# Masks added by VectorE, experts 0 and 1 split by GpSimd, an earlier first chunk, and a difference moved to VectorE, in a four-layer transformer kernel

### What is the reference?

```python
# layer 0 opens with LayerNorm(x); attention masked to its diagonal, so value and output weights are one product
sa = v @ sa_out_w.T + sa_out_b
# cross attention over 77 context positions, 16 heads, in layers 1 to 3
scores = where(mask == 0, -1e9, qh @ kh.T / sqrt(d))        # layer 1, "replace"
scores = qh @ kh.T + bias                                   # layer 2, "bias"
att = where(context_mask == 0, -inf, qh @ kh.T / sqrt(d))   # layer 3, "keep"
# layers 1 and 2: all 8 experts (256 -> 1024 -> 256) for every token, weighted by top 4 or top 2
y = sum_e weight[e] * (act(x @ w1[e] + b1[e]) @ w2[e])
# layer 3: feed-forward, its GELU linear between steps of 1/4, values rounded to 1/256
h = low + (position in the step) * (gelu at upper end - gelu at lower end)
```

### Which lines change?

In layers c and d the mask or bias is no longer added by extra matmuls through the identity, but by one VectorE instruction per unit from PSUM to SBUF; the copy of the turned probabilities, before shared by ScalarE and VectorE there, is ScalarE's alone. Expert 0 of both expert layers is multiplied in three fp32r products like the others, and GpSimd splits the weights of experts 0 and 1 as soon as they have landed, ahead of the expert stage. VectorE splits the tokens before expert 0 instead of during it. In the first block the first chunk of x is scaled before the second is measured, the weights "v" are sent before the second chunk, and the product of these weights stands before the second chunk's turn. In layer 3's network VectorE takes GpSimd's difference, and the GELU table is loaded after the first unit's copies instead of before them.

```diff
@@ -242,7 +237,7 @@
     LAG = 2
-    low_heads = 8 if adjust == "replace" else 4
+    low_heads = 4 if by_chunks else 8
     value_banks = 1 if by_chunks else 2
...
@@ -319,18 +314,12 @@
             if n >= 2:
-                pe.wait_ge(s_sub, n - 1)
+                pe.wait_ge(adjusted if adjust else s_sub, n - 1)
             for j in range(nj):
                 to = m.ps[:, 2 * (n % 2) + j, 0:4 * S2]
-                added = adjust in ("keep", "bias")
                 mm = pe.matmul(to, qT[:, fb, i * P:(i + 1) * P], k_diag[:, fb, h:h + 4, :].rearrange("p h s -> p (h s)"),
-                               start=True, stop=not added)
-                if adjust == "keep":
-                    mm = pe.matmul(to, m.ident[:, :], low[:, :, :].rearrange("p h s -> p (h s)"), start=False, stop=True)
-                if adjust == "bias":
-                    head = hv * part + 4 * j
-                    mm = pe.matmul(to, m.ident[:, :], bias_t[:, i, head:head + 4, :].rearrange("p h s -> p (h s)"), start=False, stop=True)
+                               start=True, stop=True)
             mm.then_inc(s_full, 1)
...
@@ -485,7 +472,8 @@
             dve.wait_ge(adj, 2)
-            dve.tensor_scalar(low[:, :, :], keep[:, :].unsqueeze(1).broadcast_to([P, 4, S2]), -1.0, BIG, ALU.add, ALU.mult).then_inc(adj, 1)
+            dve.tensor_scalar(low[:, :], keep[:, :], -1.0, BIG, ALU.add, ALU.mult).then_inc(adj, 1)
+            dve.wait_ge(adj, 3)
         if adjust == "replace":
@@ -512,8 +500,14 @@
             if adjust == "replace":
-                dve.tensor_tensor(s4, source, cap[:, i:i + 1, :].unsqueeze(1).broadcast_to([P, nj, 4, S2]), ALU.min).then_inc(replaced, 1)
-                dve.wait_ge(replaced, n + 1)
+                dve.tensor_tensor(s4, source, cap[:, i:i + 1, :].unsqueeze(1).broadcast_to([P, nj, 4, S2]), ALU.min).then_inc(adjusted, 1)
+            if adjust == "keep":
+                dve.tensor_tensor(s4, source, low[:, :].unsqueeze(1).unsqueeze(1).broadcast_to([P, nj, 4, S2]), ALU.add).then_inc(adjusted, 1)
+            if adjust == "bias":
+                head = hv * (n % nr)
+                dve.tensor_tensor(s4, source, by_bank(bias_t[:, i, head:head + hv, :]), ALU.add).then_inc(adjusted, 1)
+            if adjust:
+                dve.wait_ge(adjusted, n + 1)
                 source = s4
...
@@ -701,20 +695,21 @@
         turn0(0)
-        turn0(1)
         wsv, wso = m.weight(pe, "v", "wsv"), m.weight(pe, "v", "wso")
         mm.then_inc(sv_full, 1)
+        columns_ready(pe)
         for k in range(KD):
         pe.matmul(m.ps[:, 7, 0:D], m.ones[0:1, 0:P], m.row_bso[:, :], start=False, stop=True).then_inc(sv_full, 1)
+        turn0(1)
+        product1(0)
         turn0(2)
+        product1(1)
         turn0(3)
-        product1(0)
-        product1(1)
         pe.wait_ge(bias_evac, 1)
@@ -862,17 +857,18 @@
         n0.factor(act, 0)
+        evac0(0)
         n0.factor(act, 1)
-        evac0(0)
-        evac0(1)
         n0.factor(act, 2)
-        n0.factor(act, 3)
         act.wait_ge(sv_full, 1)
         act.activation(w[:, :, :], m.ps[:, 6, :].rearrange("p (i d) -> p i d", i=KD), ACT.Copy).then_inc(sv_evac, 1)
+        evac0(1)
+        n0.factor(act, 3)
         evac0(2)
+        n1.factor(act, 0)
         evac0(3)
-        n1.factor(act, 0)
         n1.factor(act, 1)
+        columns_ready(act)
         xa.context_scalar(act)
@@ -1002,12 +998,12 @@
         measure0(0)
+        scale0(0)
         measure0(1)
-        scale0(0)
         scale0(1)
         measure0(2)
+        scale0(2)
         measure0(3)
-        scale0(2)
         scale0(3)
...
@@ -1432,20 +1428,18 @@
     names = ["w1_high", "w2_high", "w1_split", "w2_split", "src_high", "src_split", "h_full", "h_raw", "h_high",
-             "h_split", "y_step", "y_evac", "shifts", "shifted", "w2_last"]
+             "h_split", "y_step", "y_evac", "shifts", "shifted", "w2_last", "ahead1", "ahead2"]
     first = NETS.index((name, 0))
     (w1_high, w2_high, w1_split, w2_split, src_high, src_split, h_full, h_raw, h_high,
-     h_split, y_step, y_evac, shifts, shifted, w2_last) = r.semaphores(name, names)
+     h_split, y_step, y_evac, shifts, shifted, w2_last, ahead1, ahead2) = r.semaphores(name, names)
-    split = range(1, n_exp)
-    slots = 2
+    slots = AHEAD = 2
     xh, xl = sb("xh", [P, KD, TB], F32R), sb("xl", [P, KD, TB], F32R)
     w2h, w2l = sb("w2h", [P, slots, NF, D], F32R), sb("w2l", [P, slots, NF, D], F32R)
-    whole = room[1][:, 0:RING * TB].rearrange("p (r q) -> p r q", r=RING)
     hh, hl = sb("hh", [P, RING, TB], F32R), sb("hl", [P, RING, TB], F32R)
...
@@ -1486,43 +1473,28 @@
             at_f = slice(f * P, (f + 1) * P)
-            if e == 0 and f == 0:
-                src_ready(pe, TB)
-                m.landed(pe, first)
-            if e >= 1 and f == 0:
+            if J == 0:
                 pe.wait_ge(src_split, 1)
-                pe.wait_ge(w1_split, PIECES * (nth(e) + 1))
+            if f == 0:
+                pe.wait_ge(w1_split, PIECES * (e + 1))
             if J >= RING:
-                pe.wait_ge(h_raw, min(J - RING + 1, NF))
-            if J - RING >= NF:
-                pe.wait_ge(h_split, J - RING + 1 - NF)
+                pe.wait_ge(h_split, J - RING + 1)
+            s = e % slots
             for k in range(KD):
-                if e == 0:
-                    mm = pe.matmul(m.ps[:, f % RING, 0:TB], raw1(0)[:, k, at_f], src[:, k, :], start=k == 0, stop=k == KD - 1)
-                else:
-                    s = nth(e) % slots
-                    mm = three(m.ps[:, f % RING, 0:TB], w1h[:, s, k, at_f], w1l[:, s, k, at_f], xh[:, k, :], xl[:, k, :], k == 0, k == KD - 1)
+                mm = three(m.ps[:, f % RING, 0:TB], w1h[:, s, k, at_f], w1l[:, s, k, at_f], xh[:, k, :], xl[:, k, :], k == 0, k == KD - 1)
             mm.then_inc(h_full, 1)
         def out_of(e, f):
-            if e == 0:
-                pe.wait_ge(h_raw, f + 1)
-            else:
-                pe.wait_ge(h_split, (e - 1) * NF + f + 1)
+            pe.wait_ge(h_split, e * NF + f + 1)
             if f == 0:
-                if e >= 1:
-                    pe.wait_ge(w2_split, PIECES * (nth(e) + 1))
+                pe.wait_ge(w2_split, PIECES * (e + 1))
                 if e >= 2:
                     pe.wait_ge(y_evac, TC * (e - 1))
+            s = e % slots
             for i in range(TC):
                 at_i = slice(i * P, (i + 1) * P)
-                to = m.ps[:, 4 + e % 2, i * D:(i + 1) * D]
-                start = f == 0 and i == 0
-                if e == 0:
-                    mm = pe.matmul(to, whole[:, f % RING, at_i], raw2(0)[:, f, :], start=start, stop=f == NF - 1, skip_group_check=True)
-                else:
-                    s = nth(e) % slots
-                    mm = three(to, hh[:, f % RING, at_i], hl[:, f % RING, at_i], w2h[:, s, f, :], w2l[:, s, f, :], start, f == NF - 1)
+                mm = three(m.ps[:, 4 + e % 2, i * D:(i + 1) * D], hh[:, f % RING, at_i], hl[:, f % RING, at_i], w2h[:, s, f, :], w2l[:, s, f, :],
+                           f == 0 and i == 0, f == NF - 1)
             mm.then_inc(y_step, 1)
...
@@ -1559,14 +1531,13 @@
         def high_of(e, f):
-            s = nth(e) % slots
+            s = e % slots
             if f == 0:
                 m.landed(act, first + e)
-                if nth(e) >= slots:
-                    act.wait_ge(h_full, free_for(e))
+                act.wait_ge(h_full, free_for(e))
             for q in ((0, 1), (2,), (3,))[f] if f < 3 else ():
                 act.activation(piece1(w1h[:, s], q), piece1(raw1(e), q), ACT.Copy).then_inc(w1_high, 1)
-            if f == 3 and nth(e) >= slots:
+            if f == 3:
                 act.wait_ge(y_step, free_for(e))
@@ -1576,41 +1547,49 @@
                     routing.gates.scalar(act)
-                if J == NF + 6 and rows is not None:
+                if J == 6 and rows is not None:
                     routing.turn.scalar(act)
                 full = m.ps[:, f % RING, 0:TB]
-                if e == 0:
-                    if f >= RING:
-                        act.wait_ge(y_step, f - RING + 1)
-                    act.activation(whole[:, f % RING, :], full, func, bias=bias).then_inc(h_raw, 1)
-                else:
-                    if J - NF >= RING:
-                        act.wait_ge(y_step, J - RING + 1)
-                    act.activation(hh[:, f % RING, :], full, func, bias=bias).then_inc(h_high, 1)
-                    act.activation(full, full, func, bias=bias).then_inc(h_raw, 1)
+                if J >= RING:
+                    act.wait_ge(y_step, J - RING + 1)
+                act.activation(hh[:, f % RING, :], full, func, bias=bias).then_inc(h_high, 1)
+                act.activation(full, full, func, bias=bias).then_inc(h_raw, 1)
                 if J == gates_at and not logits_first:
                     routing.gates.scalar(act)
-                if e + 1 < n_exp:
```

(122 more changed lines are left out.)

1 line of the change is left out of this document (removed).

### What does the profiler show before the change?

How to read it: one execution, slowest core, us unless ns; L and a number is a source line. 1 busy time by engine, 2 the same in 40 slices (tenths; PEclk the granted TensorE clock), 3 DMA queues, 4 the chain that set the end, 5 groups by cost and what they waited for, 6 DMA issues and landing times. The chain is left out here.

```text
span 594.2 us, 12003 instructions; the slowest of 8 cores (583.3 to 594.2 us)
## 1 busy us (share of the span) xinstructions
PE 564.6 (95%) x4564; PEld 463.2 (78%) x4564; DVE 383.4 (65%) x827; ACT 353.1 (59%) x760; POOL 66.7 (11%) x75
## 2 busy tenths in 40 slices
PE   6999899999999999798999999999998999999986
PEld 5777799986644444586789999997888999997764
DVE  4678646568899995106466688745455778745566
ACT  3455666742567768443556777643558788853460
POOL 0485454301000000000000000000000000000020
PEclk8999999999999999799999899999998999999997
DMA  8883100007820000019615865442006646100000
GB/s 217 266 247 102 43 1 2 2 21 249 260 86 1 2 2 2 0 48 318 180 40 161 269 214 208 143 145 88 2 0 202 225 152 226 50 2 1 2 0 18
DMA packets 44230, 62.31 MB, mean 105 GB/s; under 512 B 7727, under 2 KB 37260, under 8 KB 43982
## 3 DMA queue, kind: packets, MB, share of 16 engines
q1 hardware_dynamic: 44174, 61.56, 32.7%
HBM read 57.83 MB, written 5.03 MB: 106 GB/s over the span
## 5 line engine op out<-in xcount | busy, mean ns | idle before, releaser
L2169 DVE TENSOR_REDUCE self_mp<-ps 128x1 f32<-128x512 f32 x128 | 81.3, 685 | 5.6 <-PE ps L2036 2.9
L1640 DVE TENSOR_TENSOR f_hl<-ps,f_hh 128x256 fp32r<-128x256 f32 x112 | 47.5, 424 | 53.9 <-ACT ps L1592 47.6
L2141 ACT ACTIVATE self_pr<-ps 128x1024 f32<-128x1024 f32 x64 | 65.4, 1025 | 26.2 <-PE ps L2102 26.2
L1482 PE MATMUL ps<-f_xh,f_w1h 128*128 128x256 f32 x224 | 65.8, 294 | 0.0
L1482 PE MATMUL ps<-f_w2h,f_hh 128*128 128x256 f32 x224 | 64.8, 289 | 0.0
L1484 PE MATMUL ps<-f_xh,f_w1l 128*128 128x256 f32 x224 | 64.6, 288 | 0.0
L1483 PE MATMUL ps<-f_xl,f_w1h 128*128 128x256 f32 x224 | 64.6, 288 | 0.0
L1483 PE MATMUL ps<-f_w2l,f_hh 128*128 128x256 f32 x224 | 64.5, 288 | 0.0
L1484 PE MATMUL ps<-f_w2h,f_hl 128*128 128x256 f32 x224 | 64.4, 287 | 0.0
L1482 PEld LDWEIGHTS ps<-f_xh,f_w1h 128*128 128x128 f32 x224 | 44.2, 197 | 0.5 <-issue 0.3
L1483 PEld LDWEIGHTS ps<-f_xl,f_w1h 128*128 128x128 f32 x224 | 44.3, 198 | 0.2
(11 more groups left out here) (381 smaller groups left out, 1280.0 us busy)
## 6 DMA issues: line engine op xcount, KB each, us to landing
raw<-in_f_w SPq DMA_DIRECT2D x38, 1024.0 KB, 9.1
raw<-in_fa_w SPq DMA_DIRECT2D x2, 1024.0 KB, 12.8
self_kk<-self_keys SPq DMA_DIRECT2D x1, 2048.0 KB, 13.8
bias_table<-bias_by_offset SPq DMA_DIRECT2D x2, 616.0 KB, 8.4
x_tok<-in_x_rows SPq DMA_DIRECT2D x4, 256.0 KB, 6.3
square_a_sb<-in_square_a SPq DMA_DIRECT2D x1, 1024.0 KB, 8.6
rows_a<-in_rows_a SPq DMA_DIRECT2D x1, 1024.0 KB, 12.1
square_slots<-in_square_s SPq DMA_DIRECT2D x1, 1024.0 KB, 13.6
```

The lines of the kernel that those rows point to most:

```text
L1482: pe.matmul(out, st_h, mv_h, start=first, stop=False, skip_group_check=True)
L1640: dve.tensor_tensor(hl[:, f % RING, :], full, hh[:, f % RING, :].bitcast(F32), ALU.subtract).then_inc(h_split, 1)
L2141: act.activation(pr[:, step // 2 % 2, :, heads[0]:heads[0] + 2, :].rearrange("p k h q -> p h k q"), m.ps[:, 2 * (step % 2):2 * (step % 2) ...
L2169: dve.tensor_reduce(mp[:, g % 2, i, j, half:half + 1], source, AX, ALU.max).then_inc(misc_free, 1)
```

### What were the times without the change?

| what | value |
|---|---|
| time before, three runs | 601.75 us median (601.55 to 602.07) |
| the profiled execution | 596.35 us, its slowest core's span 594.2 us |
| busy on that core (core 4) | TensorE 564.6 us (95%), VectorE 383.4, ScalarE 353.1, GpSimd 66.7 |
| mean granted TensorE clock, cores 0 to 3 and 4 to 7 | 0.985 to 0.997 and 0.970 to 0.979 |
| granted clock 310 to 330 us, 330 to 350 us, 580 to 594 us | 0.90, 0.89, 0.76 |
| TensorE in 350 to 370 us (fp32r experts, clock 1.00) | 20.00 us busy, 169 matmuls |
| first block: factors of the first chunk of x done; its scaling starts; first product L693 starts | 6.03 us; 8.61 us; 16.65 us |
| layer b: region starts; first product of expert 0 | 268.3 us; 299.55 us |
| layer c: region starts; first product of expert 0 | 399.2 us; 430.97 us |
| GpSimd on 128x512 float32: rounding copy L1135, subtraction L1137 | 0.61 us, 1.27 us |
| VectorE: scores less cap L515, maximum L518, subtraction L520 (128x616) | 0.80 us each |
| VectorE's copy of turned probabilities L532 (77x512), layers c and d | 0.68 us |

### What happened to the run time?

Faster: a run takes 1.4% less time than it did.

| | before | after |
|---|---|---|
| median of the timed runs | 601.7 us (601.55 to 602.07) | 593.36 us (591.44 to 593.88) |
| ratio after to before | | 0.9856, 95% interval 0.9842 to 0.9871 |
| profiled execution | 596.35 us, span 594.2 us | 593.88 us, span 592.1 us |
| mean granted clock, cores 0 to 3 | 0.985 to 0.997 | 0.958 to 0.973 |
| mean granted clock, cores 4 to 7 | 0.970 to 0.979 | 0.971 to 0.979 |

The kernel became 8.3 us faster. The two profiled executions differ by only 2.5 us. In the one of before the four cores of one die never show a granted clock of 0.81; in the one of after all eight cores do, in the expert stages. So whole spans of these two profiles can't be subtracted from each other. Stages outside the experts can, if the shortest of the eight cores is taken in each.

The account below looks back on a forecast made before the run. TensorE was taken to bound the expert stages, the engines in turn the attentions, VectorE the last network, and data landing the first 20 us. Terms -1.5 - 2.5 - 3.3 + 4.5 - 1.5 - 0.5 = -4.8 us gave 597.0 us, range 592.5 to 601.0.

Parts of the forecast that it names:

- the attentions c and d: Attentions of layers c and d: with masks on VectorE they get the shape of b, 13.24 against 14.89 us, 1.65 us off each.
- the last network: Layer 3's network: three blocked VectorE instructions get back about 1.05 us each, four differences add 2.7 us; 0.5 us off with the tail.
- the step that failed: Expert stages: expert 0 in fp32r products instead of float32 takes 1.5 us off in layer b and 2.5 in c.
- The fp32r expert 0: Expert 0 of layers b and c: 96 fp32r matmuls take 11.4 us where 32 float32 products take 13.8 us.
- the start: Start of expert 0: tokens split first, first activation in three steps; about 1 us in b, hidden in c by router's hidden product.
- VectorE against GpSimd: Attentions b and c: VectorE instructions wait about 0.4 us on average beside GpSimd's splitting; 2 us lost in b, 2.5 in c.
- The first block: Start of kernel: first chunk scaled 2.5 us sooner, weight product about 1.2 us sooner; 1.5 us off at the end.
- The slower side: Attentions and clock: full 1.27 us waits for some ten instructions per attention, and earlier 0.90 clock; about 606 us, chance 0.09.

### Why was the prediction right in direction and too small in size?

The prediction was 597.0 us (592.5 to 601.0) against 593.36 measured: the right direction and inside the range, with -4.8 us forecast where -8.3 us came. That the stages at full clock add up to nearly the forecast (-4.95 us, below) is luck in part: several of its terms were too large, and their errors offset each other.

**The main cause** is the attentions c and d. With their mask or bias added by VectorE instead of by extra matmuls, and nothing else changed, the kernel took 586.36 us beside 592.38 on the same chip (ratio 0.9912, 0.9878 to 0.9946), the largest part by itself. The stages show 1.68 and 1.69 us of it on every core. The rest of the measured 5.2 us is within its interval (-3.2 to -7.2 us); part of it may be in how often the clock fell, as the last network took 25.4 us on all eight cores of that profile, and 26.2 us on average in the profile of before. The prediction had 1.65 us per attention, from the shape of attention b, which already worked in this way. That step held to 0.04 us. In the whole change attention d kept its 1.7 us, and attention c lost 2.3 us again to what is told below.

**The second cause was missed, and it is the step that failed.** The prediction took 2.5 us off layer c's expert stage, because three fp32r products are shorter than a float32 one, and 1.5 us off layer b's. At full clock, with the expert part alone on the kernel before, the trace shows 2.8 and 0.76 us, but in layer c mostly not for that reason, so that the size came out near 2.5 us is luck. The change also moves the router's gates from expert 1 to expert 0. In expert 1 ScalarE had to load two tables (1.28 us each) while it also split the next expert's weights, and TensorE ran dry for 1.9 us: 15.1 us where the later experts took 11.5. Moving only the gates, with float32 and the old splitting kept, shortened that stage from 100.89 to 98.84 us and the kernel from 592.38 to 588.05. The run moves the gates as a whole, so the share of the table loads in it is read from the trace and was not tested by itself. About 0.7 of the 2.8 us are left for the fp32r products and the splitting ahead. Behind the wait the clock also fell to half on 10 of 24 cores, which made the stage 1.5 us longer there, and on none of 40 with the gates moved. The diff held that line, and the prediction's sum had no term for it. The Trainium skill's page "ScalarE: Activation LUTs", section "What ACT_TABLE_LOAD costs", gives about 1283 ns for a table load and about 2.66 us for each switch, a drain included. The trace agrees with the first figure (1.28 us); a drain does not show in it, as the load starts 0.02 us behind the activation before it and the next activation 0.01 us behind the load.

**The fp32r expert 0 itself was oversized.** From its first product to the start of its last second product expert 0 went from 15.3 to 14.6 us in layer b and from 16.0 to 15.6 in layer c at full clock, 0.7 and 0.4 us. The pace was as predicted (0.12 us per matmul), but the start costs more than the 1 us granted: with 96 matmuls of expert 0 and 12 of expert 1 in this stretch, 108 x 0.12 = 13.0 us would be work, so 1.6 us in b and 2.6 us in c are waits. The activation's three steps and the table loads lie in them; their shares were not measured. The prediction had the start hidden in c, and it was not.

**VectorE against GpSimd** was about right in size in c and too large in b, and wrong in where it acts. The prediction had 2.0 us in attention b and 2.5 in c, with each maximum's subtraction, each k_diag product and each norm's scaling waiting 0.4 us on average. With the expert part alone b took 0.96 us more on its shortest core (1.24 as the mean of eight) and c 2.20 more. In both, part of this is the split of the tokens, which now stands between the norm and expert 0's first product: when the tokens were ready the delay was 0.32 us in b and 1.47 in c, and the other 0.64 and 0.73 us came in the split. Its two instructions took 0.42 and 0.69 us in the kernel before, 0.52 and 0.98 beside GpSimd in b, and 1.15 and 0.98 to 1.10 in c. The subtractions mostly waited 0.1 us (0.90 to 0.92 in place of 0.80), and only the first one in b took up to 1.70 us on some cores. In c the k_diag product and the norms' scalings waited. VectorE in attention b, then VectorE and GpSimd in attention c, slowest core of after:

```profile
276.73 1.61 DVE L514 TENSOR_TENSOR xb_sc<-xb_sc,xb_mx 128x616 f32<-128x616 f32 x1
279.91 0.90 DVE L514 TENSOR_TENSOR xb_sc<-xb_sc,xb_mx 128x616 f32<-128x616 f32 x1
...
404.17 2.99 DVE L487 TENSOR_TENSOR xc_k_diag<-xc_kT,head_rows 128x616 f32<-128x616 f32 x2
...
404.80 1.70 POOL L1571 TENSOR_TENSOR f_w1l<-raw,f_w1h 128x512 fp32r<-128x512 f32 x1
...
429.46 1.06 DVE L583 TENSOR_SCALAR normed_c<-x,after_c_mv,after_c_rs 128x256 f32<-128x256 f32 x1 [0.60 <-ACT after_c_rs L577]
431.47 1.15 DVE L1612 CAST f_xh<-n 128x512 fp32r<-128x512 f32 x1 [0.95 <-ACT n L1240]
432.65 0.98 DVE L1614 TENSOR_TENSOR f_xl<-n,f_xh 128x512 fp32r<-128x512 f32 x1
```

and the k_diag product without GpSimd beside it, in the kernel with the masks alone:

```profile
395.03 1.50 DVE L492 TENSOR_TENSOR xc_k_diag<-xc_kT,head_rows 128x616 f32<-128x616 f32 x2
```

Two products take 2.99 us beside the splitting and 1.50 without; a scaling takes 1.06 in place of 0.41. GpSimd waits as well: its subtraction of 1.27 us took 1.70. The Trainium skill's page "GPSIMD Engine Reference", section "Key points", says that GpSimd shares its SBUF interfaces with VectorE and contends with VectorE's instructions in a two-port mode or with two SBUF inputs. By that rule the k_diag product and the maximum's subtraction can be hit, and not the instructions with one input from PSUM or the maximum; the trace agrees: in attention c of after the additions from PSUM took 0.78 to 0.80 us and the maxima 0.80 us beside the splitting, as without it.

**The first block** gave 1.1 us with its new order as the only change (1.5 predicted), and **the last network** 0.15 us of stage length on the shortest core (0.5 predicted): three blocked instructions of VectorE are gone, but four differences of 0.68 us have come to the engine that sets the pace there.

**The slower side** that the prediction named had two conditions. VectorE did not lose a full subtraction each time. The prediction put this side at about 606 us, which does not follow from its own terms: ten waits of 1.27 us in each of two attentions are 25 us in place of 4.5, and that gives 618 us. The lower clock of 0.81 was a matter of the chip and of the stretch: in layer c it came in expert 2 or later with the whole change, and already in experts 0 and 1 where expert 0 stayed in plain float32 and GpSimd split nothing (stage c 100.38 against 102.79 us, means of eight cores). So the new expert part did not bring the low clock on earlier; it put it off. The Trainium skill, page "TensorE: Matmul & The Clock Gate", section "Seeing it yourself", describes a limit of 13/16 of the clock for a whole die once three of its cores run dense matmuls, held while the load lasts. The trace agrees in the value of 0.81 and in that all four cores of a die show it or none. It differs in that on one chip no core of four profiles showed it under this load, and in that where it came it did not last: at most 60 of the 102 us of layer b's experts.

**What stays open:** by stages at full clock the change is worth 1.1 (first region) + 0.76 + 2.8 (experts b, c) + 1.7 (attention d) + 0.15 (last network) - 0.96 - 0.6 (attentions b, c) = 4.95 us. Measured were 8.3 us, and 7.4 us when the whole change ran again beside the kernel before on another chip. The fall of the clock to half in expert 1 of layer c (1.5 us where it happens) is gone after the change, and in the last network a fall that lengthens the stage by 1.5 to 2.2 us was seen on 3 of 24 cores with the new code and on 11 of 40 with the old; both may belong in the gap. So may the clock as a whole: on the other chip the mean granted clock of the two dies rose from 0.959 and 0.972 before to 0.963 and 0.979 with the change (means of eight and four executions). How much of the gap the clock of 0.81 carries was not settled: the one profile of the kernel before has it on one die only, about 40 us of it on each core there, where the two profiles with the change have 75 and 90 us on the cores of one die.

### What carries over to other kernels?

A line in a diff that only moves small work (a softmax of 16 columns) can be worth more than the new arithmetic beside it (2.05 against about 0.7 us in layer c): look for what else the engine has to do in the stretch that the work leaves, above all where its function needs another table. When two stages do the same work in two ways, the faster one in the trace is the best estimate for the other (13.24 us measured, 13.22 got). And a gain on an engine's own count of passes has to be charged with the start of its pipeline: of 2.3 us less work in expert 0 of layer b, 0.7 us reached the end.

### What did the runs show of the hardware?

- The granted clock of 0.81 does not cost in proportion where matmuls are short: fp32r matmuls of 256 columns ran 0.120 us apart at 1.00 and 0.133 us apart at 0.81, and an expert took at most 12.8 us instead of 11.5 with 0.81 through nearly all of it (11% more, where 1/0.81 would be 23%).
- Two chips gave 592.4 and 600.9 us for the same kernel before; in the profiles taken on the first no core showed 0.81, in those on the second all did. Absolute times did not carry over from chip to chip; the whole change's ratio was 0.9856 in the first comparison and 0.9877 on the second of these chips, and on the first of them it was not measured.
- A clock that falls to half for a few us makes a stage's length jump by steps: 100.9 or 102.4 us for layer c's experts, 25.4 or 27.6 us for the last network, within one execution on different cores.
- The same VectorE instruction beside GpSimd's splitting took between its own time and almost three times as long: the maximum's subtractions of 0.80 us took 0.80 to 1.70 us, and the rounding copy of the tokens, 0.42 us alone, 0.52 in layer b and 1.15 in layer c.
